# A third row buffer, second weights gathered straight from f32, and expert 7's first weight loaded whole by SyncE

## The diff under test

It adds a third row buffer, which takes the place of the scratch tile `ez` (2 KB a partition); `ez`'s users go to `spr`, which lies over the new buffer, and for later chunks the softplus writes in place in PSUM. The second weights are no longer cast in DRAM: both halves are gathered from the f32 tensor `w2m`, as the second half was before. Expert 7's first weight is cast whole in DRAM, and SyncE loads both of its halves; before, it loaded one and GpSimd's queue the other, from f32. There are 56 casts instead of 76.

```diff
-MIDDLE = (1, 6, 2, 5, 3, 4)
-CAST_END = (3, 9, 16, 23, 30, 36, 42, 48, 55, 62, 69, 76, 76)
+MIDDLE = (1, 6, 2, 5, 3, 4, 7)
+CAST_END = (3, 8, 13, 18, 23, 28, 33, 38, 43, 48, 52, 56, 56)
...
     y_d = dram("y", [N + NDUMP, D], F32, kind="ExternalOutput")
-    w1b_d = nc.dram_tensor("w1b", [6656, 2048], BF16).ap()
-    w2b_d = nc.dram_tensor("w2b", [3072, 2048], BF16).ap()
+    w1b_d = nc.dram_tensor("w1b", [7168, 2048], BF16).ap()
     rows_d = nc.dram_tensor("xrows", [NE * CAP, ROW // 2], I32).ap()
     w1g_d = w1b_d.rearrange("(r c) n -> r (c n)", c=4)
-    w2g_d = w2b_d.rearrange("(r c) n -> r (c n)", c=4)
     w2f_d = w2m_d.rearrange("(r c) n -> r (c n)", c=4)
...
         innerX, _ = at("innerX", 128, BF16)
-        ez, _ = at("ez", 512, F32)
         ogT, o_ogT = at("ogT", 2048, BF16)
...
         row1, _ = at("row1", ROW, BF16)
-        row = [row0, row1]
+        row2, o_row2 = at("row2", ROW, BF16)
+        row = [row0, row1, row2]
         h2T, _ = at("h2T", 1024, BF16)
...
         sgs = at("sgs", 2048, BF16, o_row)[0]
+        spr = at("spr", 512, F32, o_row2)[0]
         sg0 = at("sg0", 2048, BF16, o_gbc)[0]
...
+        def row_of(c):
+            return row[c % 3] if c < 14 else rowl[c - 14]
+
         ta, _ = at("ta", 320, F32, o_Sb)
...
         d_rt = sem("d_rt")
-        d_pre = [sem("d_pre%d" % e) for e in range(NE)]
-        d_sc = [sem("d_sc0"), sem("d_sc1")]
+        d_pre = [None] + [sem("d_pre%d" % e) for e in range(1, NE)]
+        d_sc = [sem("d_sc%d" % j) for j in range(3)]
         d_row = [sem("d_row%d" % j) for j in range(NRG)]
...
                     if c == 14:
-                        sp.wait_ge(d_pre[7], 16 * 4)
+                        sp.wait_ge(d_pre[7], 16 * 8)
                         sp.wait_ge(d_row[0], 16)
-                        sp.dma_start(out=w1q[1][:, 0:8192], in_=w1g_d[1536:1664, :], max_dma_last_dim=4096).then_inc(d_w1[1][1], 16)
+                        for u in range(2):
+                            sp.dma_start(out=w1q[1][:, u * 8192:(u + 1) * 8192],
+                                         in_=w1g_d[1536 + u * 128:1664 + u * 128, :],
+                                         max_dma_last_dim=4096).then_inc(d_w1[1][2 * u + 1], 16)
                     store_y(c)
...
                     for n in range(n0, n1):
-                        e, m = (MIDDLE[n // 12], n % 12) if n < 72 else (7, n - 72)
-                        if m < 8:
-                            r0, r1 = e * 1024 + m * 128, (e - 1) * 1024 + m * 128
-                            g.dma_start(out=row_pairs(w1b_d, r1), in_=row_pairs(w1_d, r0)).then_inc(d_pre[e], 16)
-                        else:
-                            r0, r1 = (e - 1) * 1024 + (m - 8) * 128, (e - 1) * 512 + (m - 8) * 128
-                            g.dma_start(out=row_pairs(w2b_d, r1), in_=row_pairs(w2m_d, r0)).then_inc(d_pre[e], 16)
+                        e, m = MIDDLE[n // 8], n % 8
+                        r0, r1 = e * 1024 + m * 128, (e - 1) * 1024 + m * 128
+                        g.dma_start(out=row_pairs(w1b_d, r1), in_=row_pairs(w1_d, r0)).then_inc(d_pre[e], 16)
...
                             out=rows_d, out_offset=bass.IndirectOffsetOnAxis(posi[:, k:k + 1], 0),
-                            in_=(row[c % 2] if c < 14 else rowl[c - 14]).bitcast(I32), in_offset=None).then_inc(d_sc[c % 2], 16)
+                            in_=row_of(c).bitcast(I32), in_offset=None).then_inc(d_sc[c % 3], 16)
...
                 def gather_w2(s, u):
-                    c = ORDER[s] if u == 0 else 2 * ORDER[s] + 1
+                    c = 2 * ORDER[s] + u
                     g.indirect_dma_start(
                         out=w2q[QUEUE[s]][:, u * 8192:(u + 1) * 8192], out_offset=None,
-                        in_=w2g_d if u == 0 else w2f_d,
-                        in_offset=bass.IndirectOffsetOnAxis((widx2 if u == 0 else widx)[:, c:c + 1], 0),
-                        bounds_check=halves_end if u == 0 else weights_end,
+                        in_=w2f_d,
+                        in_offset=bass.IndirectOffsetOnAxis(widx[:, c:c + 1], 0),
+                        bounds_check=weights_end,
                         oob_is_err=False).then_inc(d_w2[QUEUE[s]][2 * u], 16)
...
                         e = TURN[n] if QUEUE[n] == 0 else 7 - TURN[n]
-                        g.wait_ge(d_pre[e], 16 * 12)
+                        g.wait_ge(d_pre[e], 16 * 8)
                     for u in range(2):
...
                         return
-                    if s == 0:
-                        g.wait_ge(v_tab, 3)
                     for u in range(2):
...
                 g.wait_ge(v_g0, 1)
-                g.wait_ge(d_sc[0], 32 * 8)
-                g.wait_ge(d_sc[1], 32 * 8)
+                for j in range(3):
+                    g.wait_ge(d_sc[j], 32 * (6 if j == 0 else 5))
                 gather_rows(0)
...
                 next_w1(0)
-                first_w1(1, (2,))
                 for s in range(4):
...
                         next_w1(s + 1)
-                    if s == 0:
-                        first_w1(1, (3,))
-                    elif s < 3:
+                    if 0 < s < 3:
                         first_w2(1, (2 * s - 1,))
...
                     pe.wait_ge(v_kdT, P + 1)
-                    transposes(T, row[O % 2], 8).then_inc(t_Th, 1)
+                    transposes(T, row[O % 3], 8).then_inc(t_Th, 1)
                     pe.wait_ge(a_v, 4 * P + 2)
...
                     q = QUEUE[s]
-                    if q == 1 and j == 0:
-                        pe.wait_ge(d_w1[1][int(TURN[s] == 0)], 16 * max(1, TURN[s]))
-                    elif j != 1 if q == 1 else TURN[s] == 0 or j == 2 or j == 0:
-                        if q == 0 or j == 2 or TURN[s] == 0:
-                            pe.wait_ge(d_w1[q][j], 16 * (TURN[s] + 1))
+                    if q == 0 and (TURN[s] == 0 or j % 2 == 0):
+                        pe.wait_ge(d_w1[0][j], 16 * (TURN[s] + 1))
+                    elif q == 1 and j % 2 == 0:
+                        pe.wait_ge(d_w1[1][j + (TURN[s] == 0)], 16 * max(1, TURN[s]))
                     if 4 * s + j >= 3:
...
                     act.wait_ge(t_gk2, n + 1)
-                    if n > 0:
+                    if 0 < n < 8:
                         act.wait_ge(a_gl, n)
-                    act.activation(out=ez, in_=bank, func=AF.Exp, scale=-1.0).then_inc(a_e, 1)
+                    ex = spr if n < 8 else bank
+                    act.activation(out=ex, in_=bank, func=AF.Exp, scale=-1.0).then_inc(a_e, 1)
                     act.wait_ge(a_e, n + 1)
-                    act.activation(out=g[:, hf * 512:(hf + 1) * 512], in_=ez, func=AF.Ln,
+                    act.activation(out=g[:, hf * 512:(hf + 1) * 512], in_=ex, func=AF.Ln,
                                    bias=one).then_inc(a_gl, 1)
...
                     if c > 3:
-                        ve.wait_ge(d_sc[c % 2], 32 * (c // 2 - 1))
+                        ve.wait_ge(d_sc[(c - 4) % 3], 32 * ((c - 4) // 3 + 1))
                     ve.tensor_copy(out=posi[:, 2 * (c % 4):2 * (c % 4) + 2],
...
                 evict_og(15, 1)
-                add_out(14, 1, R[2], ez)
-                residual(14, 1, ez)
+                ve.wait_ge(d_sc[2], 32 * 4)
+                add_out(14, 1, R[2], spr)
+                residual(14, 1, spr)
                 stats2(14)
...
                 ve.bn_stats(out=st2[:, 0:6], in_=xs[3][:, 0:512])
-                add_out(15, 1, SA, ez)
-                residual(15, 1, ez)
+                add_out(15, 1, SA, spr)
+                residual(15, 1, spr)
                 ve.wait_ge(x1, 32)
...
                                  op0=ALU.mult, op1=ALU.add)
-                ve.tensor_scalar(out=wof2, in0=es, scalar1=128.0, scalar2=ptb, op0=ALU.mult, op1=ALU.add)
                 chained(ve.tensor_tensor(out=chg[:, 1:40], in0=es[:, 1:40], in1=es[:, 0:39], op=ALU.not_equal))
...
                                  op=ALU.add).then_inc(v_tab, 1)
-                chained(ve.scalar_tensor_tensor(out=wof2, in0=chg, scalar=-float(BIG), in1=wof2,
-                                                op0=ALU.mult, op1=ALU.add))
-                ve.tensor_single_scalar(out=widx2, in_=wof2, scalar=float(BIG - 128),
-                                        op=ALU.add).then_inc(v_tab, 1)
...
-                ve.wait_ge(v_tab, 3)
+                ve.wait_ge(v_tab, 2)
                 ve.wait_ge(d_y[0], 64)
```

More of the change, by code:

```diff
@@ L211, in build_program @@
         gidx, widx = tab("gidx", 40, I32), tab("widx", 80, I32)
-        wof2, widx2 = tab("wof2", 40), tab("widx2", 40, I32)
         gate, geq, sidx = tab("gate", 4), tab("geq", 4), tab("sidx", 4, I32)
@@ L530, in _ @@
                 weights_end = g.to_reg(1535)
-                halves_end = g.to_reg(767)
                 def gather_rows(s):
@@ L993, in _ @@
                 pe.wait_ge(v_dga, 1)
-                pe.matmul(R[1], onesf, ez, start=True, stop=True).then_inc(t_ga, 1)
```

(11 more changed lines are left out.)

## The computation

```python
# x: [8, 2048, 1024]; D = 1024, 4 heads, 8 experts, hidden size 2048
h = layernorm(x) * (1 + ca) + sa
q, k, v = h @ Wq.T, h @ Wk.T, h @ Wv.T               # 1024, 1024, 2048 columns
g = log_sigmoid(h @ Wgk1.T @ Wgk2.T + b) / 32        # decay, one per channel
o = gated_linear_attention(q, k, v, g)               # causal, by chunks
x = x + ga * ((rmsnorm(o) * silu(h @ Wg.T)) @ Wout.T)
h = layernorm(x) * (1 + cb) + sb
p = softmax(h @ router_w.T)                          # top 2 of 8 experts, renormalized
x = x + gb * sum over e of gate[:, e] * (gelu(h @ w1[e]) @ w2[e])
```

## The kernel as it stood

| | |
|---|---|
| time, median of 3 runs | 1354.05 us (1343.48 to 1429.13) |
| profiled execution, its own time | 1344.75 us |
| its span, slowest core (core 7) | 1343.2 us |
| spans of the 8 cores | 1324.4 to 1343.2 us |
| mean granted TensorE clock | 0.978 to 0.984 |
| TensorE matmul busy | 1231.2 us, 92% of the span |
| software DMA queue (q0) | 171.82 MB, 73.8% of 16 engines' span |
| `w1b<-w1t` | 52 transfers of 512 KB, 25.5 us from issue to landing |
| `w2b<-w2m` | 24 transfers of 512 KB, 26.3 us |

### Its profile

How to read it: one execution, slowest core, us unless ns; L and a number is a source line. 1 busy time by engine, 2 the same in 40 slices (tenths; PEclk the granted TensorE clock), 3 DMA queues, 4 the chain that set the end, 5 groups by cost and what they waited for, 6 DMA issues and landing times.

```text
span 1343.2 us, 23149 instructions; the slowest of 8 cores (1324.4 to 1343.2 us)
## 1 busy us (share of the span) xinstructions
PE 1231.2 (92%) x7553; PEld 608.9 (45%) x7553; DVE 659.6 (49%) x1725; ACT 446.7 (33%) x895; POOL 388.3 (29%) x423
## 2 busy tenths in 40 slices
PE   1689998999999999999983999999899989999997
PEld 1334444444444444444441554445455444455543
DVE  1322677676767667676674333333233333333332
ACT  1334635555555555555551111111111111111110
POOL 3000002221112222111213444443354244444332
PEclk9899999999999999999996999999999989999999
DMA  9998998899999889999997898359836973277323
GB/s 171 180 178 143 153 143 169 141 133 118 141 145 140 138 134 134 130 124 148 145 170 201 154 232 188 64 154 281 195 54 187 267 190 62 40 195 141 51 32 48
DMA packets 53940, 195.24 MB, mean 145 GB/s; under 512 B 23710, under 2 KB 24094, under 8 KB 42048
## 3 DMA queue, kind: packets, MB, share of 16 engines
q0 software_dynamic: 47104, 171.82, 73.8%
q1 hardware_dynamic: 6720, 21.93, 6.3%
HBM read 578.84 MB, written 78.18 MB: 489 GB/s over the span
## 4 chain that ended last, share of the span: by engine, by line
PE 73%; DMA 15%; DVE 4%; issue 4%; ACT 2%; POOL 1%; DVEq 0%; another core or an unknown queue 0%; ACTq 0%; POOLq 0%
PE R L671 19%; PE R L1180 18%; PE SA L1203 9%; PE SB L1203 9%; DMA xrows<-row,posi 6%; PE R L739 5%; DMA wv<-w2m,widx 4%; PE T L636 4%; PE O L636 2%; DMA mst<-wmod 2%; DMA wo<-WoutT 1%; PE O L687 1%; DMA xrows<-rowl,posi 1%; PE R L1215 1%; PE O L689 1%
## 5 line engine op out<-in xcount | busy, mean ns | idle before, releaser
L1512 ACT ACTIVATE he<-R 128x512 bf16<-128x512 f32 x156 | 93.1, 597 | 500.2 <-PE R L1180 500.2
L1180 PE MATMUL R<-wqk,hT 128*128 128x512 bf16 x672 | 160.4, 383 | 3.5 <-DMA wqk<-w1b,widx 1.9
L1582 DVE TENSOR_SCALAR hT<-T,modc 128x128 bf16<-128x128 bf16 x412 | 108.5, 335 | 77.1 <-PE T L636 77.1
L1180 PE MATMUL R<-wg,hT 128*128 128x512 bf16 x576 | 136.1, 379 | 0.0
L2129 DVE SCALAR_TENSOR_TENSOR yb<-SA,gate,gbc 128x512 f32<-128x512 f32 x38 | 28.5, 751 | 208.5 <-PE SB L1203 201.8
L1203 PE MATMUL SA<-wv,heT 128*128 128x512 bf16 x320 | 124.0, 388 | 7.4 <-DMA wv<-w2m,widx 7.4
L497 POOL DMA_INDIRECT xrows<-row,posi x28 | 28.5, 1017 | 333.2 <-DVE posi L1730 329.2
L1203 PE MATMUL SB<-wv,heT 128*128 128x512 bf16 x320 | 124.0, 387 | 0.0
L739 PE MATMUL R<-wo,ogT 128*128 128x512 bf16 x448 | 103.7, 379 | 2.2 <-DVE tmp L1609 1.0
L671 PE MATMUL R<-wv,hT 128*128 128x512 bf16 x416 | 97.6, 383 | 8.3 <-DVE kd L1774 8.3
L1203 PE MATMUL SA<-wo,heT 128*128 128x512 bf16 x272 | 103.1, 379 | 0.8 <-DMA wo<-w2m,widx 0.8
(11 more groups left out here) (400 smaller groups left out, 1926.8 us busy)
## 6 DMA issues: line engine op xcount, KB each, us to landing
w1b<-w1t POOLq DMA_DIRECT2D x52, 512.0 KB, 25.5
w2b<-w2m POOLq DMA_DIRECT2D x24, 512.0 KB, 26.3
xring<-x SPq DMA_DIRECT2D x19, 512.0 KB, 16.6
y<-xring SPq DMA_DIRECT2D x16, 512.0 KB, 8.3
mst<-wmod POOLq DMA_DIRECT2D x8, 768.0 KB, 14.8
mst<-wmod POOLq DMA_DIRECT2D x8, 512.0 KB, 20.9
wqk<-WqkT POOLq DMA_DIRECT2D x4, 1024.0 KB, 45.2
wv<-WvT POOLq DMA_DIRECT2D x4, 1024.0 KB, 70.5
```

The lines of the kernel that those rows point to most:

```text
L1180: mm = pe.matmul(R[(4 * s + j) % 3], hT2[s % 2][:, k * 128:(k + 1) * 128], w1q[q][:, w0:w0 + 512], start=(k == 0), stop=(k == 7))
L1512: act.activation(out=he[s % 2][:, j * 512:(j + 1) * 512], in_=R[(4 * s + j) % 3], func=AF.Gelu).then_inc(a_he, 1)
L1582: mm = ve.tensor_scalar(out=dst[:, k * 128:(k + 1) * 128], in0=src[:, (k - k0) * 128:(k - k0 + 1) * 128], scalar1=col(c_scale, k), scalar2 ...
```

## Timing with the edit

Change in run time: +1.0%.

The changed kernel took 1359.92 us (median of 11 runs, 1354.69 to 1367.69), the kernel before 1347.78 us beside it. The ratio is 1.0102 (95% interval 1.007 to 1.0134): about 14 us slower, clear of noise. The medians count every run, the ratios only those in which neither half of the chip ran at a lowered clock (before: 7 of 11, with a median of 1346.16 us).

The account below looks back on a forecast made before the run. The prediction took TensorE to bound both stages, with the DMA engines the bound for a while where experts change in the second. Sum: 1344 + 31 - 10 = 1365 us, range 1338 to 1387 us.

Parts of the forecast that it names:

- The place: Second stage, two bursts near 893 to 973 and 1022 to 1103 us: both queues change experts, extra 15.6 us each come through whole.
- the two other bursts: Bursts at 780 and 1182 us: they have DMA slack behind them and should absorb their extra time.
- The 31 us: Second stage, two long bursts: f32 halves add 15.6 us to each, 31 us in all.
- the price of the f32 half: Change of expert, second stage: a half of 2.1 MB costs about 13.6 us instead of 5.8 us, 7.8 us more.
- a relief: Burst at 780 us: absorbs its extra time also because half of expert 7's first weight no longer loads from f32.
- The 10 us of the first stage: First stage: parts of the 8.3 us of kd waits and 17.3 us row wait come back, 10 us for both.
- a shorter wait for the first gathered rows: End of first stage: less queued ahead of the last scatters returns a part of TensorE's 17.3 us wait.
- The rival: f32 gathers overlap better: extra shrinks to some 5 us, 25 us of waits go, about 1324 us; over 2% faster: 0.1.

## Looking back

### Why the prediction was right, and where its terms were off

The main cause of the outcome is the second stage: the first half of each second weight is now gathered from f32, at twice the bytes read, while the DMA engines are already the bound. With that half taken from a bf16 tensor of the same size (with it the data are not the right ones, but the bytes are those of the kernel before), and nothing else changed, the kernel took 1338.69 instead of 1366.73 us on the same chip, and TensorE's waits for second weights fell from 13.8 to 2.1 us in the mean of the cores (1.8 us in the kernel before) and from 28.9 to 8.9 us on core 7 (8.2 us before).

The prediction said: TensorE bounds both stages; the second stage gets 31 us longer in two bursts in which both queues change experts, the first stage gives back 10 us, and the time goes from 1344 to 1365 us. Direction, place and rough size came out (ratio 1.0102, interval 1.007 to 1.0134; 1359.92 us). That the sum came so near is in part luck: the profiled executions differ by 14.5 us, not 21, as the loss was 9.8 us smaller than forecast and the gain, on the slowest core, 3.3 us smaller. Point by point:

- **The place was right.** On core 7, the slowest, all added waits for second weights lie in the two bursts near 940 and 1090 us, where both queues change experts; the two other bursts that were to absorb theirs, near 780 and 1200 us, have none. Waits for second weights: 4.0 and 4.2 us per burst before, 9.9 and 11.0 us after.
- **The 31 us were too much; 21.2 us were measured on the slowest core.** The step that was mis-sized is the price of the f32 half, 13.6 us against 5.8 us for bf16, read from a single stretch of 154 GB/s. In the kernel before that was near what a half took (12.4 and 13.1 us from the landing of the half ahead of it to its own), but it didn't carry over: with both halves in f32 the stretches wrote mostly 196 to 226 GB/s, and the second f32 half landed 10.4 to 11.0 us after the first. By 9.9 us (2.1 MB at 213 GB/s) to 11.0 us, an estimate, a half costs 4.1 to 5.2 us more than 5.8 us, or 8 to 10 us a burst instead of 15.6 us. Nor did all of it come through, as the forecast had it: the waits grew by 5.9 and 6.8 us a burst, 12.7 us in place of 31 us.
- **Two terms were missing, which hid a part of that error.** TensorE's matmul busy time from the first product on rose by 6.5 us (598.2 to 604.7 us), with the granted clock down after waits (0.66 from 970 to 980 us, 0.97 in the mean instead of 0.98). The size of this term isn't steady: with expert 7's first weight loaded as before, core 7 waited 24.9 us for second weights and its matmul busy time was only 599.5 us. And the wait for a first weight near 733 us rose by 2.1 us. The sum 12.7 + 6.5 + 2.1 = 21.3 us matches the 21.2 us.
- **SyncE's load was taken for a relief and is a cost.** The prediction let the first burst absorb its extra half, also because half of expert 7's weight no longer came from f32. No wait for second weights did appear there. But SyncE now moves 4.2 MB at once beside the first gathers: a share of 0.99 and 360 GB/s in the 15 us from the first product on (720 to 735 us), with TensorE busy for 11.02 us of 15. In the kernel before it was busy for 13.11 us of the first 15 after its first product. With the old load put back it was 14.88 us, the wait for that first weight fell from 4.5 to 1.7 us in the mean of the cores, and the kernel took 1359.44 us against 1366.73 us; as the intervals of the two overlap (1.0024, 0.9985 to 1.0063; 1.0047, 1.0009 to 1.0084), the waits are shown and the gain in time is not.
- **The 10 us of the first stage were near in size, and half of the reason given failed.** The first product of the second stage came 6.7 us earlier on the slowest core and 12.7 us in the mean of the cores. The prediction took a part from a shorter wait for the first gathered rows; that wait stayed (17.3 us before, 18.5 us after), because TensorE arrived earlier by as much as the rows did. The gain is the waits for kd: VectorE waited for a scatter to empty a row buffer, 8.6 us before and not at all after, and TensorE's waits for kd, which VectorE writes, were the same microseconds (8.3 us to 0.2 us). Two parts of the change act here, and in the mean of the cores they add up. With the third buffer alone (ratio 0.9959, interval 0.9944 to 0.9975) the kd waits vanish (9.4 us in the mean before), but with all 76 casts the last scatter takes 15.54 us instead of 8.48 us on core 7, and the wait for the rows grows from 15.7 to 23.1 us in the mean: 4.0 us are kept. With 56 casts and two buffers 8.9 us are kept, and 2.8 us of kd waits stay. With both it is 12.7 us. The larger part is thus the casts left out, and they are left out because the f32 halves need none: the gain and the loss are two sides of one choice.
- **The rival** that the f32 gathers would overlap so well that only some 5 us are lost, while all 25 us of waits for kd and rows go, fell with the first trace: 21.2 us were lost and 6.7 us gained on the slowest core.

On the growing wait for the rows: with the third buffer alone a scatter of 0.26 MB, issued on the queue that holds the casts and the weight loads, took 15.54 us to land. The Trainium skill says, on its page "DMA: Bandwidth & Descriptors", section "Two DMAs through the same engine are not ordered", that within one queue of one DMA engine descriptors start in order. The trace is in line with that.

The same page of the Trainium skill, section "Issuing engines are not separate DMA queues", says that transfers issued from different engines run on the same 16 DMA engines and interleave. The trace agrees here too: in the changed kernel the chain of waits shows 6.88 us for a gather into `wqk` issued from GpSimd at 726.38 us beside SyncE's load of 4.2 MB, and 4.79 us in the kernel before, beside a load of half the size.

What stays open: how much of the 14 us is SyncE's load, and whether the loss depends on the chip, as the ratios of 1.0102 on one chip and 1.0047 on another have intervals that overlap. It does depend on the core: some gained (the span of core 6 fell from 1341.1 to 1324.9 us) while core 7, both of whose queues change experts in each of the two bursts, set the time. That this sets core 7 apart from the others isn't shown.

### What to carry to other kernels

Work moved into a stage where the DMA engines already end the longest waits can cost more there than it gave where it was taken away: here 17.7 us against 12.7 us in the mean of the cores. Price it by more than one stretch of where it lands, by bytes read, and look for slower matmuls after new waits. A gain on one engine reaches the end only as far as what the next stage waits for comes earlier too; here a third buffer ended 9.4 us of waits and brought 4.0 us. And where a change has several parts, try them apart: of the kernels measured with the right data, the one with the third buffer alone was the fastest against the kernel before (0.9959, interval 0.9944 to 0.9975). The traffic of the old weights with the new buffer and 56 casts reached 0.9857 (0.9782 to 0.9932), but that kernel leaves out the 24 casts which the right data would need, and with them the time they would take.

### What the runs showed of the hardware

- A gather that turns f32 into bf16 on the way writes far less: mostly 196 to 226 GB/s in the stretches in which the f32 halves land, against 338 to 360 GB/s in bf16 ones, both with the DMA engines full. Were all of the first f32, they would read 392 to 452 GB/s, an upper estimate. The Trainium skill, page "DMA: Bandwidth & Descriptors", section "Specifications", puts the HBM limit of a core at about 358 GB/s, half of what a stack gives to two. The bf16 stretches of 10 and 15 us lie near it, but SyncE's bf16 load moved 2.88 MB in 7.1 us, 406 GB/s, so for a short time a core gets more.
- The rate isn't steady: one stretch of 10 us wrote 164 GB/s and the next ones 209 and 226 GB/s, at nearly the same DMA share. A price taken from one stretch, 13.6 us for a half, stood against 10.4 to 11.0 us between the landings of two f32 halves.
- A gather whose indices are all out of bounds still waits its turn: the one into `wqk` at 726.38 us had nothing to move (GpSimd's queue moved 0.00 MB from 726.3 to 733.4 us, SyncE's 2.88 MB), and TensorE lost 4.0 us to it. It took 6.88 us to land; in the kernel before, gathers into `wqk` landed in 2.1 us at the least.
